# Narrower key ranges in the top-25 picks of a four-layer graph network, and two row maxima moved in one graph

### What is the reference?

```python
def layer0(A, X, W, b):                     # S = 25
    mask = A != 0
    scores = jnp.where(mask, -jnp.arange(N, dtype=jnp.float32), -jnp.inf)
    vals, idx = jax.lax.top_k(scores, S)    # the 25 lowest neighbours
    valid = vals > -jnp.inf
    feats = jax.vmap(lambda x, i: x[i])(X, idx)
    agg = jnp.where(valid[..., None], feats, -jnp.inf).max(axis=2)
    agg = jnp.where((mask.sum(-1) <= S)[..., None], jnp.maximum(agg, 0.0), agg)
    return relu(concat([X, agg], -1) @ W + b)

x = x + layer0(adj, relu(layernorm(x)), ...)
x = x + attention1(relu(layernorm(x)), adj, ...)
x = x + attention2(relu(layernorm(x)), adj, ...)
x = x + two_graph_convolutions(relu(layernorm(x)), adj == 1, ...)
```

### What was edited?

Pass `n` of a pick now sees the keys of the first 8, 16, 24 and at last all 25 groups: two passes on each of the first three widths, one on the last. In the iteration with `left == 1`, graph 6, the maxima of tiles 6 and 7 of graph 7 stand behind the second split; in the others they stay where they were.

```diff
@@ -834,7 +834,8 @@
 
             def pick_pass(q, t, n):
 
-                keys = found[:, t, :, :].rearrange("p s b -> p (s b)")
+
+                keys = found[:, t, 0:min(8 * (n // 2) + 8, SAMPLES), :].rearrange("p s b -> p (s b)")
                 eight = slice(8 * (n // 2), 8 * (n // 2) + 8)
                 dve.wait_ge(dve_step, spread_done[t])
                 if n % 2 == 0:
@@ -1087,7 +1088,7 @@
                 split(g, 0)
                 if left >= 2:
                     mark(placed_at)
-                if left >= 1:
+                if left >= 2:
                     reduce(g + 1, 6)
                     reduce(g + 1, 7)
                 if left >= 3:
@@ -1101,6 +1102,9 @@
                 if left >= 3:
                     select(g + 3, o, (1, 2), range(0, 5))
                 split(g, 1)
+                if left == 1:
+                    reduce(g + 1, 6)
+                    reduce(g + 1, 7)
                 if left >= 3:
                     select(g + 3, o, (1, 2), range(5, PASSES))
                 divide(g, 1)
```

### What did one profiled run look like?

The page is one execution under the profiler, slowest core; times in us unless marked ns, Lnnn a source line. Parts: engine busy times, 40 slices in busy tenths (PEclk is TensorE's granted clock), DMA queues, the critical chain, the costliest instruction groups (busy, mean ns, idle before and its releaser), DMA issues.

```text
span 1649.6 us, 20659 instructions
## 1 busy us (share of the span) xinstructions
PE 1037.9 (63%) x6146; PEld 675.9 (41%) x6146; DVE 1257.5 (76%) x3552; ACT 681.8 (41%) x1119; POOL 1079.9 (65%) x1057
## 2 busy tenths in 40 slices
PE   0030067478846778477957778577946874768777
PEld 0020043364426444363536444453426442734373
DVE  7989676997879868997879867997879555754472
ACT  1030034344525355444625454445534462644443
POOL 3777777776777577776777677776777677750000
PEclk9999988689978889689868888689978898888889
DMA  5364342325413262315412262316312241112000
GB/s 176 110 191 112 91 139 58 89 47 168 149 49 85 78 214 74 88 45 172 147 49 85 81 225 59 88 44 201 117 51 61 81 150 45 50 40 89 0 1 13
DMA packets 95588, 157.27 MB, mean 95 GB/s; under 512 B 20342, under 2 KB 62332, under 8 KB 95372
## 3 DMA queue, kind: packets, MB, share of 16 engines
q1 hardware_dynamic: 62060, 88.62, 16.3%
q0 software_dynamic: 33312, 66.45, 15.5%
HBM read 142.41 MB, written 12.58 MB: 94 GB/s over the span
## 4 chain that ended last, share of the span: by engine, by line
POOL 38%; DVE 24%; issue 19%; PE 13%; ACT 3%; DMA 2%; POOLq 1%; DVEq 0%; ACTq 0%; SPq 0%
POOL gath L424 33%; PE psA L1232 6%; POOL gath L419 4%; DVE score L940 4%; DVE stats L744 2%; DVE found L843 2%; DVE top L841 2%; DVE tmp L920 2%; DMA gath<-h_rows,order 1%; DVE best L909 1%; PE psC L1381 1%; ACT hn L588 1%; DVE found L826 1%; PE psD L1228 1%; DVE hcT L920 1%
## 5 line engine op out<-in xcount | busy, mean ns | idle before, releaser
L424 POOL DMA_INDIRECT gath<-h_rows,order x913 | 942.9, 1033 | 306.7 <-issue 275.8
L909 DVE TENSOR_REDUCE best<-gath 128x128 f32<-128x3200 f32 (+7 forms) x64 | 207.6, 3251 | 127.8 <-DMA gath<-h_rows,order 127.1
L1197 PE MATMUL psB<-ident,hn 128*128 128x128 f32 x192 | 53.3, 434 | 270.7 <-ACT hn L588 247.9
L549 ACT ACTIVATE prob<-score,negmax 128x1024 f32<-128x1024 f32 x128 | 147.1, 1149 | 139.7 <-DVE negmax L940 83.3
L588 ACT ACTIVATE hn<-xs,shift,root 128x128 f32<-128x128 f32 x168 | 66.9, 481 | 266.5 <-DVE shift L757 266.5
L1232 PE MATMUL psA<-mask,score 128*128 128x512 bf16 x768 | 169.7, 381 | 0.0
L1197 PEld LDWEIGHTS psB<-ident,hn 128*128 128x128 f32 x192 | 34.3, 217 | 285.1 <-ACT hn L588 260.8
L1349 PE MATMUL psB<-prob,gz 128*128 128x512 f32 x256 | 129.8, 637 | 20.8 <-ACT gz L559 20.5
L1302 PE MATMUL psA<-gn,probT 128*128 128x128 f32 x1024 | 131.0, 285 | 0.0
L1302 PEld LDWEIGHTS psA<-gn,probT 128*128 128x128 f32 x1024 | 125.3, 201 | 1.0
L1232 PEld LDWEIGHTS psA<-mask,score 128*128 128x128 bf16 x768 | 75.7, 99 | 100.8 <-issue 12.9
(11 more groups left out here) (179 smaller groups left out, 2281.7 us busy)
## 6 DMA issues: line engine op xcount, KB each, us to landing
raw<-in_adj_dram SPq DMA_DIRECT2D x64, 512.0 KB, 4.1
kraw<-in_adj_dram SPq DMA_DIRECT2D x64, 512.0 KB, 5.5
gath<-h_rows,order POOLq DMA_INDIRECT x977, 2.5
h<-in_x_dram SPq DMA_DIRECT2D x8, 512.0 KB
h_rows<-h SPq DMA_DIRECT2D x8, 512.0 KB, 3.8
xs<-in_x_dram SPq DMA_DIRECT2D x8, 512.0 KB, 4.6
hn<-agg_rows SPq DMA_DIRECT2D x8, 512.0 KB, 7.3
out_dram<-xs SPq DMA_DIRECT2D x8, 512.0 KB, 3.5
```

Source lines behind the costliest of these rows:

```text
L424: return nc.gpsimd.indirect_dma_start(out=dst[0:parts], out_offset=None, in_=h0_rows[q][:, :], in_offset=bass.IndirectOffsetOnAxis(ap=orde ...
L549: nc.scalar.activation(prob[:, t % 2, :], score[:, t % 2, :], ACT.Exp, bias=negmax[:, t:t + 1], scale=-1.0, accum_out=total[:, t:t + 1]).t ...
L909: V.tensor_reduce(out=best[:, t, :], in_=rows.rearrange("p (s c) -> p c s", c=C), axis=AX_X, op=ALU.max).then_inc(reduced, 1)
L1197: last = nc.tensor.transpose(dst[:, t * P:(t + 1) * P], src[:, t * P:(t + 1) * P], ident[:, :])
```

### How long did it take before?

| | before |
|---|---|
| time, median of 3 | 1651.63 us (1646.77 to 1656.37) |
| profiled execution, its time | 1651.56 us |
| profiled execution, span | 1649.6 us |
| VectorE (DVE) busy | 1257.5 us, 76% |
| GpSimd (POOL) busy | 1079.9 us, 65% |
| TensorE (PE) busy | 1037.9 us, 63% |
| ScalarE (ACT) busy | 681.8 us, 41% |
| mean granted clock of TensorE | 0.86 |

### Did it help?

| | before | after |
|---|---|---|
| time, median of 5 | 1651.63 us (1646.77 to 1656.37) | 1635.49 us (1634.23 to 1636.32) |
| ratio after to before | | 0.99, 95% interval 0.988 to 0.992 |
| span of the profiled execution | 1649.6 us | 1633.5 us |
| VectorE busy | 1257.5 us | 1242.1 us |
| GpSimd busy | 1079.9 us | 1077.7 us |

What follows compares the result with a forecast made beforehand. The prediction took one loop to set the pace: VectorE waits for gathered rows, and its lists start GpSimd's next gathers. 1651.6 less 10.5 (picks) less 1.5 (move) gave 1639.6, said as 1640 us, range 1634 to 1648.

Steps and rivals of the forecast that it cites:

- 10.5 us for the picks: Picks on the VectorE-GpSimd loop: 216 fewer columns a tile save 1.75 us a graph, 10.5 us over iterations 0 to 5.
- 1.5 us for the move: Graph 6: the first divide no longer waits for two maxima, about 2 us earlier; 1.5 us kept after the give-back.
- The price of a column: VectorE's pick passes: 1.01 ns a column, so 0.22 us saved a tile.
- The first two graphs' picks add nothing: Picks ahead of the iterations: taken as hidden behind GpSimd's gathers, so they add no gain.
- 0.5 to 1 us given back: Graph 6: tile 7's scatter leaves some 10 us later; maxima reload comes near the second sums' end, costing 0.5 to 1 us.
- The strongest case for a slower kernel: GpSimd's gathers close the loop, picks give nothing; late scatter holds TensorE's transposes 4 us, less 2 us gained: 1654 us.

### Why was the prediction right, and which terms were too small?

The forecast was 1640 us, 11.6 us faster, with a range from 1634 to 1648; measured were 1635.49 us, 16.1 us faster. The mechanism held: shorter picks on the loop between VectorE and GpSimd, and a divide that no longer waits for gathered rows. The sum of 10.5 us for the picks and 1.5 us for the move was too small by 4.1 us. By the profiled pair 0.7 us of that lie in the picks' leg of the loop, 0.5 ahead of the loop, 1.1 in the tail with the move, and 1.8 in stretches that the change does not touch.

**The main cause: 1728 columns fewer per graph on the one leg of VectorE that the next graph's gathers wait for.** The loop runs from the third tile's gathered rows through VectorE's norm, picks, second attention and classes to the sorted lists, and from those through GpSimd's gathers to the next third tile. The leg of VectorE in it, from the third tile's maximum to the classes, shrank from 358.87 to 347.64 us over six iterations, 11.2 us. With the narrower picks alone the kernel took 1636.64 us against 1651.7 (ratio 0.9905, 0.9886 to 0.9924). The place counts, not the amount of work: the columns given back as two dummy maxima on this leg brought the changed kernel from 1635.49 to 1647.67 us, and behind the lists, where VectorE's waits for the rows took most of them up, it took 1632.49 us.

**The price of a column: right.** The forecast took 1.01 ns a column from a 100-column and a 32-column pass (249 and 180 ns), 0.22 us a tile and 10.5 us in six iterations. Passes of 64 columns took 208 to 210 ns and of 32 columns 175 to 180, in line with it; the leg lost 11.2 us, 1.87 us an iteration and not 1.75. The dummy maximum of 1024 columns took 1218 ns, 1.05 ns for each column beyond 32. The Trainium skill (VectorE: DVE Perf Modes, The TRN2 errata) gives VectorE's instructions a fixed part and, without a faster mode, one cycle of a 0.96 GHz clock per element, an estimate of 1.04 ns. For the price of a column this case's passes agree, at 1.01 to 1.05 ns, though their keys have 16 bits. Of the 58 cycles in its formula for the fixed part the Trainium skill says in the same section that they fall short of a single instruction's duration, and that about 150 cycles were measured, an estimate of 156 ns by that clock. This case is near that: a 100-column pass has 148 ns beyond its columns (249 less 101).

**The first two graphs' picks add nothing: nearly right.** The third tile's maximum of graph 1 came 0.5 us earlier. Over the traces, those with narrow picks have it at 287.59 to 288.81 us and those with wide ones at 289.20 and 289.64, about 1 us. The lists of graph 0 were made 1.3 to 1.9 us sooner in every trace with narrow picks, and most of that was hidden, as forecast. What is left is no more than single traces differ by, so a gain here is likely but not shown.

**The move of two maxima in graph 6, 2 us with 0.5 to 1 us given back: too small.** The first divide stood behind tile 7's gathered rows, 12.86 us after the sums' first weight load, and then stood behind the sums alone, at 9.34 us. The forecast let the divide start at the end of all sums; its first half needs only half of them and started 1.65 us before the second. The second convolution's sums came 2.7 us sooner after the first's. The forecast had put the end of the maxima's reload near the moment when TensorE needs them, and charged 0.5 to 1 us. The place was right and the charge was not: with both changes the transposes on TensorE began at 1480.29 us right behind its matmuls, and with the move alone its weight loads waited 0.68 us for the reload while the transposes began, counted from the matmuls ahead of them, no more than 0.01 us later. With the move alone the kernel took 1647.22 us, 4.5 us less (2.3 to 6.4). Beside the narrow picks the same move took the median only from 1636.64 to 1635.49 us, 1.2 us. So its size is not settled better than 1 to 6 us; the 2.7 us of the profiled pair were had at equal clock (last section).

**What stays open.** The leg, the start and the tail do not quite make 16.1 us in the profiled pair: 11.2 + 0.5 + 2.6 from the seventh third-tile maximum to the end is 14.3, and the rest, 1.8 us, lies in GpSimd's gathering and TensorE's sorting, which the change does not touch. GpSimd's stretch from the lists to the next third tile took 555.87 to 558.10 us in six traces that run the same gathers, and had lost nothing worth naming (557.93) with the picks alone. So this part is taken as a difference between single traces. With the move in place the times fit the leg: the picks then gave 11.7 us (1647.22 to 1635.49) where their leg shows 11.2, and the dummy work on the leg cost 12.2 us where its leg shows 11.8. Without the move they do not: the picks gave 15.1 us by medians (12.6 to 18.8), more than the 10.5 forecast, though the one profiled execution of that kernel, the slowest of four at 1640.9 us, shows 10.7. Where its other executions saved 4 us more, and why the kernel with the dummy work behind the lists took 3 us less than the change without it, no trace shows.

The strongest case for a slower kernel, GpSimd's gathers closing the loop and the late scatter holding TensorE, did not come: GpSimd waited 4.5 to 6.1 us for the lists of every picking iteration, before and after.

### What carries over to other kernels?

Where two engines pass work round a loop, find the leg that the other engine waits at, and count a saving once per turn; the same saving off that leg only makes a later wait longer. Check it by putting the saved work back as a dummy at another place: equal busy time with another end time shows what the place is worth. And in an engine that runs in order, let work whose operands come late stand behind all that is ready sooner, as long as its own result has slack: here the moved maxima ended 23.9 us after the first sums' start instead of 12.9, and their result was still just in time.

### What did the runs show of the hardware?

Part of the spread in the tail is TensorE's granted clock. Between the first and the second neighbour sums of graph 6, four kernels run the same matmuls, and their means were 0.93 before the change, 0.91 after, 0.82 with the picks alone and 1.00 with the move alone. In three of these four traces the clock fell to 0.50, the lower of its two levels (1.2 GHz), for one stretch. In this order (stretch, its length, busy us and count of PE, PEld, DVE, ACT and POOL, granted clock, DMA share, GB/s):

```profile
1478.52:1481.93 3.41, 3.41 (x8) 1.53 (x7) 2.24 (x4) 2.38 (x5) 0.00 (x0) 0.50 0.00 0
1462.44:1465.85 3.41, 3.41 (x7) 1.90 (x8) 2.10 (x4) 2.04 (x4) 0.00 (x0) 0.50 0.00 0
1461.29:1471.53 10.24, 8.75 (x18) 3.60 (x18) 4.06 (x6) 7.86 (x13) 0.34 (x1) 0.50 0.02 7
1458.30:1476.17 17.87, 15.30 (x66) 6.87 (x65) 4.29 (x7) 7.04 (x12) 8.69 (x9) 1.00 0.15 37
```

Before and after it fell for 3.41 us alike. The lower mean after only spreads the same stretch over 19.55 instead of 22.23 us, so the 2.7 us between them are not the clock's. With the picks alone it fell for 10.24 us, and the sums came 23.79 us apart. TensorE's weight loads had idled 3.13 us for the divide before the change, and 4.18 us with the picks alone.

The idle time does not settle it, though. In the kernel after and in that with the move alone TensorE did the same work with the same waits: the second half's transposes started 16.09 and 16.08 us after the first weight load. There the clock fell in one and not in the other. The four matmuls of 512 columns behind the transposes then took 3.14 instead of 1.88 us, and the second sums came at 19.55 instead of 17.87 us. So 1.7 us of the tail came and went with the clock. What set it between these runs is open, as is the clock of the executions that were not profiled.

Executions of one kernel also differ by several us: the kernel before took 1646.2 to 1655.0 us in 19 runs, that with the move alone 1642.8 to 1650.5 in ten. A difference of 2 or 3 us between single executions of these kernels says nothing.
